# Score products over one head's 64 rows, a LayerNorm moved to ScalarE, and new slot tables in a gated cross-attention block

**Profile.** The page is one execution under the profiler, slowest core; times in us unless marked ns, Lnnn a source line. Parts: engine busy times, 40 slices in busy tenths (PEclk is TensorE's granted clock), DMA queues, the critical chain, the costliest instruction groups (busy, mean ns, idle before and its releaser), DMA issues.

```text
span 149.4 us, 2666 instructions; the slowest of 8 cores (145.6 to 149.4 us)
## 1 busy us (share of the span) xinstructions
PE 127.4 (85%) x1004; PEld 68.9 (46%) x1004; DVE 89.6 (60%) x155; ACT 82.0 (55%) x148; POOL 80.7 (54%) x67
## 2 busy tenths in 40 slices
PE   7379679696988997999790699999989969999992
PEld 2034132233622232125220335866668437999881
DVE  0255868967898779669899939531333930354211
ACT  0301588899899599859764268867132320433300
POOL 8183590509609999200089996299995720005600
PEclk9999978999999999999999569999999999999999
DMA  4899999532256835199870000000000000001011
GB/s 97 183 347 286 312 318 339 226 108 75 88 108 184 320 117 171 41 267 304 235 318 0 0 4 2 0 4 0 0 0 4 0 0 4 0 4 70 2 40 35
DMA packets 6861, 17.24 MB, mean 115 GB/s; under 512 B 960, under 2 KB 2496, under 8 KB 6848
## 3 DMA queue, kind: packets, MB, share of 16 engines
q10 hardware_dynamic: 3024, 9.71, 20.6%
q1 hardware_dynamic: 3824, 7.36, 15.5%
HBM read 16.00 MB, written 1.05 MB: 114 GB/s over the span
## 4 chain that ended last, share of the span: by engine, by line
PE 58%; DVE 20%; DMA 9%; ACT 6%; issue 3%; POOL 1%; SPq 1%; POOLq 1%
PE ff_ps L290 17%; PE pv_ps L398 10%; DVE maxima L650 7%; PE mx_ps L379 5%; DMA cin<-in_ctxt 5%; PE st_ps L363 5%; DMA q_st<-max_row 4%; PE mx_ps L306 3%; DVE cin L698 3%; PE st_ps L306 2%; DVE cin L696 2%; ACT w_up L579 2%; ACT k_st L518 2%; DVE cin L693 2%; PE ff_ps L379 2%
## 5 line engine op out<-in xcount | busy, mean ns | idle before, releaser
L650 DVE TENSOR_REDUCE maxima<-mx_ps 128x1 f32<-128x512 f32 x43 | 28.9, 685 | 10.9 <-PE mx_ps L379 10.8
L536 ACT ACTIVATE probs<-st_ps 128x512 f32<-128x512 f32 x43 | 25.0, 606 | 7.8 <-PE st_ps L363 7.6
L379 PE MATMUL mx_ps<-k_st,q_st 128*128 128x512 f16 x60 | 20.5, 392 | 5.9 <-DVE maxima L650 5.0
L772 POOL TENSOR_TENSOR stage_b<-split,stage_b 128x512 f16<-128x512 f32 x8 | 9.7, 1215 | 17.2 <-ACT stage_b L493 17.0
L290 PEld LDWEIGHTS ff_ps<-xT,w_up 128*128 128x128 f16 x256 | 15.5, 99 | 5.6 <-issue 4.2
L398 PE MATMUL pv_ps<-probs,v_sb 128*32 128x512 f32 x128 | 17.9, 633 | 0.0
L363 PE MATMUL st_ps<-q_st,k_st 128*128 128x512 f16 x43 | 16.8, 391 | 1.0 <-DMA q_st<-max_row 0.5
L290 PE MATMUL ff_ps<-xT,w_up 128*128 128x128 f16 x256 | 17.2, 222 | 0.0
L290 PEld LDWEIGHTS ff_ps<-xT,w_gate 128*128 128x128 f16 x256 | 14.7, 98 | 2.4 <-issue 1.4
L290 PE MATMUL ff_ps<-xT,w_gate 128*128 128x128 f16 x256 | 15.5, 219 | 0.0
L618 DVE SCALAR_TENSOR_TENSOR hu<-split,ff_ps 128x512 f32<-128x512 f32 x8 | 5.5, 686 | 16.1 <-ACT split L499 16.1
(11 more groups left out here) (137 smaller groups left out, 227.4 us busy)
## 6 DMA issues: line engine op xcount, KB each, us to landing
stage_a<-in_wup ACTq DMA_DIRECT2D x8, 512.0 KB, 13.7
stage_b<-in_wgate ACTq DMA_DIRECT2D x8, 512.0 KB, 3.6
stage_a<-in_wdown SPq DMA_DIRECT2D x8, 512.0 KB, 6.5
xin<-in_x SPq DMA_DIRECT2D x2, 256.0 KB, 6.9
w_gate<-in_rotary ACTq DMA_DIRECT2D x2, 256.0 KB, 8.9
w_gate<-in_select SPq DMA_DIRECT2D x1, 512.0 KB, 10.4
k_st<-k_scr SPq DMA_DIRECT2D x6, 64.0 KB, 2.3
q_st<-q_scr SPq DMA_DIRECT2D x6, 64.0 KB, 2.4
```

Source lines behind the costliest of these rows:

```text
L379: mm = MM(mx_bank(m)[:, :], q_st[b][:, a, P * j:P * j + P], k_st[b][:, 2 * a + hh, :], start=True, stop=True)
L536: A(probs[:, prob_slot(s), :], st_bank(s)[:, :], ACT.Exp, scale=1.0 / (SHIFT * float(HD) ** 0.5)).then_inc(exp_done, 1)
L650: V.reduce_max(maxima[:, col:col + 1], mx_bank(m)[:, :], axis=AX.X).then_inc(mx_done, 1)
L772: G.tensor_tensor(hid[n // 4][:, tiles, 1, :], hb[:, n % 2, :].rearrange("p (e r) -> p e r", e=4), hid[n // 4][:, tiles, 0, :], ALU.subtra ...
```

**Old kernel.**

| | us |
|---|---|
| median of 3 runs (lowest to highest) | 151.92 (151.16 to 153.04) |
| the profiled execution: its own time | 151.25 |
| its span on the slowest core | 149.4 |
| TensorE busy | 127.4 |
| VectorE busy | 89.6 |
| ScalarE busy | 82.0 |
| GpSimd busy | 80.7 |

**Reference program.**

```python
def block(x, ctx):                                   # x, ctx: (16, 128, 512)
    x = x + tanh(g_xattn) * xattn(layernorm(x), ctx)
    return x + tanh(g_ffn) * ffn(layernorm(x))

def xattn(x, c):                                     # channels 128 = 8 heads x 16, T = S = 512
    q, k, v = split_heads(Wq @ x + bq), split_heads(Wk @ c + bk), split_heads(Wv @ c + bv)
    q, k = rotary(q), rotary(k)
    p = softmax(q @ k.T / sqrt(16))
    return Wo @ merge_heads(p @ v) + bo

def ternary(w):
    s = mean(abs(w)) + 1e-8
    return clip(round(w / s), -1, 1) * s

def ffn(x):                                          # 512 -> 2048 -> 512
    up, gate = x @ ternary(W_up).T, x @ ternary(W_gate).T
    return (silu(up) * gate) @ ternary(W_down).T
```

**Patch.**

`k_st` of a sequence has one block for each pair of heads instead of one for each head, and a score product takes the 64 rows of its head. The second LayerNorm is one ScalarE activation; TensorE turns it in fp32, ScalarE takes the high half out of PSUM and VectorE the low half. The maxima are turned in fp32 and scaled when copied. The low half of the first sequence's hidden values goes from GpSimd to VectorE. Four of the sums of absolute values go from ScalarE to VectorE. Six of the eight gate loads are issued by SyncE. The maxima run 15 slots ahead. From slot 50 on, score products are issued in pairs. The doubled maxima products (`MX_TWICE`) go from 24 to 8 slots.

```diff
-LEAD, RING = 14, 16
+LEAD, RING = 15, 16
-SELECT = {-12: 1, -11: 2, -5: 3}
-Q_PROJ = {-2: 1}
-ROW = {-6: 0, 2: 1, 10: 2, 18: 3, 27: 4, 34: 5, 42: 6, 50: 7}
-MX_TWICE = [-11, -10, -8, -7, -2, 1, 3, 4, 5, 6, 7, 9, 10, 22, 23, 24, 25, 26, 36, 37, 39, 40, 42, 43]
+SELECT = {-14: 1, -9: 2, -5: 3}
+Q_PROJ = {-12: 1}
+ROW = {8 * p - 7: p for p in range(BATCH * PAIRS)}
+MX_TWICE = [-12, -11, -10, -8, -7, -4, -3, -2]
...
-LOAD_GATE = {-12: 0, -11: 1, 11: 2, 14: 3, 15: 4, 18: 5, 21: 6, 26: 7}
+LOAD_GATE = {-13: 0, -12: 1}
...
-ABS_DVE = {45: (2, 4), 49: (2, 5), 50: (2, 6), 51: (2, 7)}
+ABS_DVE = {-6: (0, 3), -3: (0, 5), -1: (0, 7), 28: (1, 7), 46: (2, 4), 50: (2, 5), 51: (2, 6), 52: (2, 7)}
...
+ST_AT = {s: [s] for s in range(50)} | {s: [s, s + 1] for s in range(50, SLOTS, 2)}
...
-DOWN0_AT = {71: range(0, 4), 72: range(4, 8), 74: range(8, 16)}
+DOWN0_AT = {72: range(0, 8), 75: range(8, 16)}
...
-                    MM(st_bank(s)[:, :], k_st[b][:, 2 * a + hh, P * j:P * j + P], q_st[b][:, a, :],
+                    rows = slice(64 * hh, 64 * hh + 64)
+                    MM(st_bank(n)[:, :], k_st[b][rows, a, P * j:P * j + P], q_st[b][rows, a, :],
                        start=True, stop=True).then_inc(st_ready, 1)
...
-                        mm = MM(mx_bank(m)[:, :], q_st[b][:, a, P * j:P * j + P], k_st[b][:, 2 * a + hh, :],
+                        mm = MM(mx_bank(m)[:, :], q_st[b][rows, a, P * j:P * j + P], k_st[b][rows, a, :],
                                 start=True, stop=True)
...
-                    TR(misc16[0:8, 0:P], max16[:, 8 * p:8 * p + 8], ident16[:, :]).then_inc(misc_ready, 1)
+                    MM(misc[0:8, 0:P], maxima[:, 8 * p:8 * p + 8], ident, start=True, stop=True).then_inc(misc_ready, 1)
...
-                        for l in range(2):
-                            c = P * (2 * k + l)
-                            mm = TR(misc16[:, c:c + P], x_hl[:, l, P * k:P * k + P], ident16[:, :])
+                        mm = TR(misc[:, P * k:P * k + P], xn2[:, P * k:P * k + P], ident)
...
-                for hh in range(2):
-                    A(k_st[0][:, 2 * a + hh, :], ps[0][:, :], ACT.Identity, bias=krow_sb[hh],
-                      scale=half_sb[hh]).then_inc(sel_moved, 1)
+                A(k_st[0][:, a, :], ps[0][:, :], ACT.Identity, bias=krow_sb[:, :]).then_inc(sel_moved, 1)
...
+                if s in XN2:
+                    A(xn2[:, :], x1[b][:, :], ACT.Identity, bias=minus2[b][:, :], scale=rstd2s[b][:, :]).then_inc(xn2_done, 1)
+                if s in XT_HIGH:
...
-                    A(xT[b][:, :, :, :], misc16.rearrange("p (t l r) -> p t l r", t=TT, l=2), ACT.Copy).then_inc(misc_done, 1)
+                    A(xT[b][:, :, 0, :], misc[:, :].rearrange("p (t r) -> p t r", t=TT), ACT.Copy).then_inc(x_high, 1)
...
-                    step(V.tensor_scalar(xn2[:, :], x1[b][:, :], mv2[b][:, 0:1], rstd2s[b][:, :], ALU.subtract, ALU.mult))
-                    V.tensor_copy(x_hl[:, 0, :], xn2[:, :]).then_inc(x_split, 1)
-                    V.tensor_tensor(x_hl[:, 1, :], xn2[:, :], x_hl[:, 0, :], ALU.subtract).then_inc(x_split, 1)
+                if s in XT_LOW:
+                    V.tensor_tensor(xT[b][:, :, 1, :], misc[:, :].rearrange("p (t r) -> p t r", t=TT), xT[b][:, :, 0, :],
+                                    ALU.subtract).then_inc(misc_done, 1)
```

More of the change, by code:

```diff
@@ L89 @@
-GATE0_DONE = {66: 0, 68: 1, 69: 2, 70: 3}
-LO0_AT = {66: 0, 68: 1, 70: 2, 71: 3}
-DOWN0_AT = {71: range(0, 4), 72: range(4, 8), 74: range(8, 16)}
+SELECT = {-14: 1, -9: 2, -5: 3}
+NORM1 = -14
+Q_PROJ = {-12: 1}
+K_HIGH, Q_HIGH = -12, -4
+V_PROJ = {4: 0, 20: 1}
+ROW = {8 * p - 7: p for p in range(BATCH * PAIRS)}
+MX_TWICE = [-12, -11, -10, -8, -7, -4, -3, -2]
+QUAD = {12: (0, 0), 14: (0, 1), 16: (0, 2), 18: (0, 3), 28: (1, 0), 30: (1, 1), 32: (1, 2), 34: (1, 3), 44: (2, 0),
+        46: (2, 1), 48: (2, 2), 50: (2, 3), 60: (3, 0), 62: (3, 1), 64: (3, 2), 65: (3, 3)}
@@ new lines @@
+O_COPY = {19: 0, 34: 1, 50: 2, 65: 3}
+OT = {21: 0, 36: 1, 53: 2, 67: 3}
+OBACK = {38: 0, 68: 1}
+WO = {41: 0, 70: 1}
+X1 = {41: 0, 70: 1}
+RSTD2 = {42: 0, 71: 1}
+O_CH = {38: 0, 68: 1}
+XN2 = {44: 0, 72: 1}
+XT = {47: 0, 74: 1}
+XT_HIGH = {46: 0, 74: 1}
+XT_LOW = {48: 0, 74: 1}
+LOAD_GATE = {-13: 0, -12: 1}
+ABS_ACT = {-13: (0, 0), -10: (0, 1), -8: (0, 2), -4: (0, 4), -2: (0, 6), 9: (1, 0), 12: (1, 1), 15: (1, 2), 18: (1, 3),
+           21: (1, 4), 24: (1, 5), 27: (1, 6), 37: (2, 0), 41: (2, 1), 45: (2, 2), 48: (2, 3)}
@@ new lines @@
+ABS_DVE = {-6: (0, 3), -3: (0, 5), -1: (0, 7), 28: (1, 7), 46: (2, 4), 50: (2, 5), 51: (2, 6), 52: (2, 7)}
+WSUM = {2: 0, 31: 1, 54: 2}
+QUANT = {3: (0, 0), 4: (0, 1), 5: (0, 2), 6: (0, 3), 32: (1, 0), 43: (1, 1), 44: (1, 2), 45: (1, 3), 55: (2, 0),
+         56: (2, 1), 57: (2, 2), 58: (2, 3)}
+ST_AT = {s: [s] for s in range(50)} | {s: [s, s + 1] for s in range(50, SLOTS, 2)}
+UP0_AT = {s: [s - 49] for s in range(49, 65)}
+UP0_DONE = {53: 0, 57: 1, 61: 2, 65: 3}
+GATE0_AT = {65: [0], 66: [1, 2], 67: [3, 4], 68: [5, 6], 69: [7, 8, 9], 70: [10, 11], 71: [12, 13, 14, 15]}
@@ L94 @@
+GATE0_DONE = {68: 0, 70: 1, 71: 2, 72: 3}
+LO0_AT = {70: 0, 71: 1, 72: 2, 73: 3}
+DOWN0_AT = {72: range(0, 8), 75: range(8, 16)}
 MISC_AT = sorted([(s, 0, ("q", b)) for s, b in Q_PROJ.items()] + [(s, 0, ("v", b)) for s, b in V_PROJ.items()]
@@ L147, in flamingo_block @@
         th, hb = (split[:, 1024 * i:1024 * (i + 1)].rearrange("p (n t) -> p n t", n=2) for i in range(2))
-        q_st, k_st = both("q_st", [P, PAIRS, SEQ], f16), both("k_st", [P, HEADS, SEQ], f16)
+        q_st, k_st = both("q_st", [P, PAIRS, SEQ], f16), both("k_st", [P, PAIRS, SEQ], f16)
         abs_up = [w_up[:, 1024 * c:1024 * (c + 1)] for c in range(8)]
         abs_gate = [hu[:, 512 * (c % 4):512 * (c % 4 + 1)].bitcast(f16) for c in range(8)]
-        abs_down = [k_st[0][:, 2 * c:2 * c + 2, :].rearrange("p a t -> p (a t)") for c in range(4)]
+        abs_down = [t[:, 2 * c:2 * c + 2, :].rearrange("p a t -> p (a t)") for t in (k_st[0], q_st[0]) for c in range(2)]
         probs = sb("probs", [P, RING, SEQ])
@@ L157, in flamingo_block @@
         x1 = xin
-        xn2, x_hl = cin[0], cin[1][:, :].bitcast(f16).rearrange("p (l t) -> p l t", l=2)
+        xn2 = cin[0]
         xT = both("xT", [P, TT, 2, P], f16)
@@ L162, in flamingo_block @@
         bk_sb, bkr_sb, bq_sb, bqr_sb, bo_sb = (one[:, c:c + 1] for c in (C_BK, C_BKR, C_BQ, C_BQR, C_BO))
-        half_sb, krow_sb = ([one[:, c + hh:c + hh + 1] for hh in range(2)] for c in (C_HALF, C_KROW))
+        krow_parts, krow_sb = [one[:, C_KROW + hh:C_KROW + hh + 1] for hh in range(2)], sb("krow", [P, 1])
         wv_sb, wo_sb, bv_sb, ident = (two[:, c:c + CH] for c in (C_WV, C_WO, C_BV, C_ID))
-        ident16 = sb("ident16", [P, P], f16)
         ones, warm = sb("ones", [P, P]), nc.const_aps.tensor(1.0, (P, 1), mybir.dt.bfloat16)
-        maxima, max16 = sb("maxima", [P, SLOTS]), sb("max16", [P, SLOTS], f16)
+        maxima = sb("maxima", [P, SLOTS])
         max_row = [sb(f"max_row{i}", [8, P], f16) for i in range(2)]
@@ L194, in flamingo_block @@
         w_loaded = [[sem(f"{n}_loaded{c}") for c in range(8)] for n in ("up", "gate", "down")]
-        consts_set, rows_set, v_ones, gate_tanh, tbo_done, ident_done = (
-            sem(n) for n in ("consts_set", "rows_set", "v_ones", "gate_tanh", "tbo_done", "ident_done"))
+        consts_set, rows_set, v_ones, gate_tanh, tbo_done = (
+            sem(n) for n in ("consts_set", "rows_set", "v_ones", "gate_tanh", "tbo_done"))
         dve_step, pool_step = sem("dve_step"), sem("pool_step")
@@ L207, in flamingo_block @@
         st_loaded = sem("st_loaded")
-        mx_ready, mx_done, max16_done, row_done = (sem(n) for n in ("mx_ready", "mx_done", "max16_done", "row_done"))
+        mx_ready, mx_done, krow_set = (sem(n) for n in ("mx_ready", "mx_done", "krow_set"))
         row_loaded = [sem(f"row_loaded{i}") for i in range(2)]
@@ L212, in flamingo_block @@
         misc_ready, misc_done = sem("misc_ready"), sem("misc_done")
-        x1_done, mv2_done, rstd2_done, x_split = (sem(n) for n in ("x1_done", "mv2_done", "rstd2_done", "x_split"))
-        abs_done, winv_done, whole = sem("abs_done"), sem("winv_done"), sem("whole")
+        mv2_done, rstd2_done, xn2_done, x_high = (sem(n) for n in ("mv2_done", "rstd2_done", "xn2_done", "x_high"))
+        abs_act_done, abs_dve_done, winv_done, whole = (sem(n) for n in ("abs_act_done", "abs_dve_done", "winv_done", "whole"))
         clipped = [sem(f"{n}_clipped") for n in ("up", "gate", "down")]
@@ L253, in values_to_sum, with low_of_hidden @@
             return stage[m][:, 1024 * c:1024 * (c + 1)]
+        def low_of_hidden(eng, E, n):
+            eng.wait_ge(hhi_done, n + 1)
+            tiles = slice(4 * (n % 4), 4 * (n % 4) + 4)
+            E.tensor_tensor(hid[n // 4][:, tiles, 1, :], hb[:, n % 2, :].rearrange("p (e r) -> p e r", e=4),
+                            hid[n // 4][:, tiles, 0, :], ALU.subtract).then_inc(hlo_done, 1)
```

(111 more changed lines are left out.)

57 lines of the change are left out of this document (11 added, 46 removed).

**Predicted.** ScalarE, TensorE and VectorE in turn set attention's pace; after the change TensorE stops being the bound and VectorE stays near 57 us. Attention's 8 us and the second LayerNorm's 2 to 3 make 10.5: 141 us, range 134 to 149.

**Effect.** Faster: a run takes 5.0% less time than it did.

The kernel after takes 144.49 us (median of four runs, 144.42 to 144.79), beside 152.24 for the kernel before: a ratio of 0.9499, 95% interval 0.9435 to 0.9563, so 5.0% faster. The profiled execution took 144.54 us, with a span of 142.6 on its slowest core (149.4 before). The longest busy times are now 120.2 us on TensorE (127.4 before), 88.3 on VectorE (89.6), 75.2 on ScalarE (82.0) and 73.8 on GpSimd (80.7). Ratios leave out executions in a slower state, which takes some per cent longer, mostly at a lower granted clock on one die, while medians are over all runs.

What follows compares the result with a forecast made beforehand.

Steps and rivals of the forecast that it cites:

- Products of two row halves run side by side and TensorE stops being the bound: Attention: score and maxima products of two heads overlap, so TensorE loses some 14 us of its 56.9.
- its three stretches: Attention in 16.0, 36.1 and 16.0 us, paced by ScalarE (busy 14.2), TensorE (34.0) and VectorE (15.0) in turn.
- The LayerNorm costs VectorE 4.8 us by the mean of its two instances: Attention: moving the first sequence's second LayerNorm frees VectorE of 4.8 us; some 0.7 come back for the low half.
- four sums of 1.2 us: Attention: four sums of absolute values add 4.8 us to VectorE, so its 56.7 us of work stays near 57.
- that stretch's 16.0 us: Attention from 71.5 us: VectorE is busy for 15.0, TensorE stands half idle and its clock falls to 0.82.
- The 68.1 us from the first row maximum to the first feed-forward product become 60: The three attention stretches: about 60 us, 8 us won, as all three engines are rarely free together.
- The second sequence's LayerNorm saves 2 to 3 us before the last feed-forward part: Path before the last feed-forward part: LayerNorm on ScalarE and the split out of PSUM save 2 to 3 us.
- The strongest way to no gain: Slots: TensorE's clock stays low, every product doubles, TensorE bounds again, near 154 us; within 2% has 0.1, slower 0.07.

**Why the prediction was right in direction and size, and where a step failed.**

The main cause: the second LayerNorm left VectorE, and above all the first sequence's. Its three operations took 6.2 us in the attention slots, and TensorE, which needed VectorE's row maxima, stood still for 5.0 us. The move alone (of both sequences), put into the kernel before, gave 145.76 us, 4.6% of the 5.0%, of which the slots had about two thirds; the kernel after with only this move undone took 152.2 us, the time of the kernel before. Most of the 6.2 us was waiting: in the run with the LayerNorm put back the same three operations took 6.29 us while GpSimd was busy for 6.23 of 6.40 us, and 1.66 us for the second sequence, where GpSimd was idle. The Trainium skill, SBUF — State Buffer, section Who interferes with whom, says that VectorE and GpSimd share a pair of ports which one of them holds for a whole instruction, that casts, scalings and operations with two SBUF inputs can need it, and that reductions never do, nor ScalarE. The trace agrees: the three took 1.92, 1.99 and 2.34 us beside GpSimd instructions of 1.94 to 2.12, a row maximum stayed at 0.68, and ScalarE's replacement takes 0.81 beside a GpSimd instruction. TensorE's clock added to it: behind its 5.0 us it was granted 0.50 of 2.4 GHz, its lower level, from 82.6 to 88.5 us, while the kernel after has 1.00 in that place. TensorE was busy for 5.18 us of these, so by estimate up to 2.6 us of the gain is this clock and not the wait itself.

The prediction said 141 us, in a range of 134 to 149; it was 144.49. Below, the slots are the stretch from the first score product to the first feed-forward product, 48.5 us now and 55.2 before, and the middle is the stretch from there to the second sequence's feed-forward part. Point by point:

- *Products of two row halves run side by side and TensorE stops being the bound.* They do: they start within 10 ns of each other, and TensorE is busy for 39.1 of the 48.5 us of the slots, VectorE for 43.4. But VectorE was as full before (46.8 of 55.2, TensorE 45.9). The Trainium skill, TensorE: Matmul & The Clock Gate, section Packing small matmuls, The mechanism, describes products in different row groups that run at once and start about 4 ns apart; the trace, with 0 to 10 ns, agrees. The prediction gave this part the gain, with 14 us less work for TensorE in its three stretches; it was 6.8 (56.9 to 50.2), under half. With the products over all 128 rows again the kernel took 147.48 us: this part is worth 2.4%, and the remainder of the change costs about as much (with both parts undone the kernel is 2.1% slower than before).
- *The LayerNorm costs VectorE 4.8 us by the mean of its two instances, and four sums of 1.2 us bring that back, so VectorE's work stays and no gain comes from there.* This step failed. The mean mixed the first sequence (6.2 us) with the second (3.3), and work was netted over a whole stretch: the sums were traded between two engines that are both on the chain (put back on ScalarE, they changed 144.49 to 144.06 us, nothing measurable), while the LayerNorm stood in a place where TensorE waited 5.0 us at one stroke. (TensorE was idle for 6.0 of that stretch's 16.0 us, not for half.) Nor did VectorE's work stay near 57 us: it went from 56.7 to 53.7, as the LayerNorm gave back 6.2, and turning the maxima took 1.9 us less, a term that the sum did not have.
- *The 68.1 us from the first row maximum to the first feed-forward product become 60.* They became 61.2 (19.6 to 80.8 us), which is near it by luck: TensorE lost half of what was reckoned, and the LayerNorm, reckoned at no gain, carried most of it.
- *The second sequence's LayerNorm saves 2 to 3 us before the last feed-forward part.* It saved nothing in the kernel after: on the slowest cores the middle took 37.6 us before and after. The LayerNorm's move alone, on the tables of before, does win 1.9 us there. The new tables lost it: on VectorE the hidden values of one quarter stand behind a residual sum that waits 3.37 us, and TensorE waits 2.38 us for them; then it runs at a lower clock (0.87 over the stretch of 13.4 us that includes this). With these two exchanged, the middle took 34.4 us and the kernel 0.9329 of the time before, by two runs of four (141.3 and 141.5 us; the other two took 144.3 and 144.8).
- *The strongest way to no gain: fewer columns, and TensorE's clock stays at its lower level.* The clock did fall, to 0.67 of 2.4 GHz from 32.3 to 48.0 us, where before it was 1.00. It did not outweigh the gain: in that stretch the chain of waits goes about half through VectorE's row maxima and sums. The other half goes through TensorE, where eight products on the chain took 2.02 us instead of 0.89. What the lower clock cost in all was not tried by itself.

**What to carry to other kernels.**

Before pricing an operation by its mean, look at its instances: one that is over three times as long beside a busy GpSimd as beside an idle one is waiting, and moving it to ScalarE gave back the wait as well here. Undo each part of a change by itself: here one part carried nearly all, another gave 2.4%, and the remainder took that back. And in an engine's fixed order, look for ready work behind an instruction that waits; one exchange was worth about 1.7% here (0.9499 to 0.9329, by two of its four runs).

**What was not expected of the hardware.**

A VectorE scaling, cast or subtraction of 128x512 took 0.43 to 0.69 us alone and 1.96 to 2.34 us beside back-to-back GpSimd instructions of about 2 us each: by these times the three took turns with GpSimd, about one full instruction for each. After TensorE's idle 2.38 us in the kernel after, the first 16 down products took 4.61 us by the chain of waits and the next 16 took 3.45. Windows of it there, with the granted clock behind the fifth pair:

```profile
105.00:107.40 2.40, 0.05 (x1) 0.00 (x0) 2.25 (x5) 0.00 (x0) 0.45 (x2) 1.00 0.00 0
107.40:109.90 2.50, 2.47 (x33) 2.42 (x34) 1.86 (x3) 1.70 (x3) 0.85 (x3) 0.76 0.00 0
109.90:114.50 4.60, 4.60 (x18) 1.91 (x17) 1.98 (x3) 0.89 (x2) 0.00 (x0) 0.76 0.00 0
114.50:118.40 3.90, 3.90 (x24) 2.00 (x22) 0.69 (x1) 0.60 (x1) 0.00 (x0) 1.00 0.00 0
```

The clock fell behind the gap and not in it, while TensorE was busy again: it was 0.50 from 108.9 to 112.0 us and came back later. TensorE waited the same 2.38 us on all eight cores of this execution, and the clock fell behind it on five of them. There the stretch from the first feed-forward product to the second sequence's took 37.4 us; on the three others, at 1.00 throughout, it took 35.8, and with the wait removed 34.2 on every core. So of the 3.2 us that the wait cost on the slowest core, half was the wait itself and half the lower clock.
